# Seventy-one products that nobody reads, put into TensorE's waits, and another order of the last four sums

## The chip, the cores and the metric

The kernel runs on one core of one Trainium2 chip. The metric is the device time of one execution in microseconds. Of the kernel before, three runs were timed: 684.96, 682.72 and 677.54 us, median 682.72 us. One more execution was taken by the hardware profiler and took 680.29 us; its span from the first to the last instruction is 678.6 us. All rows below come from that execution.

## The reference, cut to what matters

1024 tokens of width 512 pass two layers of post-norm blocks, all in float32:

```
x = layernorm(x + attn0(x))   # per token: 32 heads attend to each other (32x32 scores a token)
x = layernorm(x + ffn0(x))    # three 512x512 products with +1/-1 weights, two relus between
x = layernorm(x + attn1(x))   # 32 heads, rotary, causal window of 128 tokens, output product Wo
x = layernorm(x + ffn1(x))    # shared silu expert (width 512) + 2 of 16 routed experts (width 128)
```

`ffn1` adds for each token the shared expert's output and two routed experts' outputs, each weighted by its share. The output is the last layernorm.

## The kernel before, in words

The five engines each run a stream of instructions written out by hand; semaphores order them. A token tile is 128 tokens (T = 8 tiles, two groups of G = 4). TensorE writes to eight PSUM banks, which are handled as rings (class `Ring`, line 50): `fill` waits until the consumer has freed the bank, `filled` waits for the producer, `drained` waits for the consumer.

**First layer.** Attention and feed-forward run over two groups of four tiles. `hidden` (line 475) makes a hidden layer of a group, `last_layer` (line 488) its output. The seam between the layers is the straight list of calls that begins behind `pe.wait_ge(masks_ready, 6)` at line 615: `contexts`, `hidden(0, 1, ...)`, then `last_layer(0, 0, 1, 2)`, which waits for the last hidden piece to be split by VectorE, then `turn_x(0)`, which transposes the normalised tile 0, and so on, with the second layer's projections of the tiles 0 and 1 between.

**Second layer's attention.** The loop over `i` from -1 to 7 and `s` from 0 to 7 (line 644) is a hand-made pipeline. In pass `i` TensorE makes, mixed together: `row_scores(i+1, s)`, from which VectorE takes row maxima (line 1218); `key_scores(i, ...)`, which ScalarE exponentiates (line 1523) and GpSimd masks (lines 1885 and 1888); `weigh(i, ...)` (line 600), which multiplies the weights with the values into bank 5, called `weighing`; `project2(i+2, ...)` (line 529), the projections of a later tile, and `turn_rotated` (line 539) behind VectorE's rotation; `turn_maxima` (line 548), `context_rows` (line 551), `turn_context` (line 559) and `output` (line 566) of tile i-1. The rotated keys and queries of a tile go out to DRAM and come back stacked (SyncE's `relay_rows`, GpSimd's `stack_rows`); `row_scores` of the next tile waits for that transfer. In the passes 6 and 7 there is no tile left to project, and in pass 7 no row scores.

**Passage to the last block.** Behind the loop: `context_rows(V, 7, 1)`, `turn_context`, `output` of tile 7 (12 products), `turn_x3` (line 690; transposes of the third normalised tiles, L354), `logits_turned(0)`, `turn_x3(6, 7)`, `logits_turned(1)` (12 products each, through `product`, L343). ScalarE normalises the tiles in order between.

**Last block.** Shared expert and 31 blocks of routed tokens. The results of the routed blocks go to DRAM and are gathered per tile. For the tiles 4 to 7 the sum is closed in PSUM: `add_routed(t)` (line 804) multiplies a diagonal of shares with the gathered rows (four float32 matmul records a tile, L807), and `down` (line 750) of the last shared item adds three products a tile (L761) and tells `sum_closed`. VectorE then does, in its own order, `last_sum(4)`, `last_sum(5)`, the statistics of both, `last_sum(6)`, rates, statistics of 6, `last_sum(7)` and its statistics; ScalarE normalises (`act ... ACT.Identity`) and SyncE stores.

Of the kernel before, what the change touches and what calls it, by code (L numbers as in the profile page):

```python
# [15 lines left out]
P = 128  # L16
D = 512
DC = D // P
T = 1024 // P
G = 4  # L20
# [59 lines left out]
def build(nc, x, wq, wk, wv, bias, k0, k1, k2, s0, s1, s2, aq, ak, av, ao, gate, experts, shared,  # L80
          rope_c, factor_c, table_c, out, xs, ys):
    with ExitStack() as ctx:
# [256 lines left out]
        def _(pe):  # L339
# [260 lines left out]
            def weigh(i, pairs):  # L600
# [11 lines left out]
                                                  start=(w == 0), stop=(w == nw - 1))  # L612
                mm.then_inc(weighed, 2)

            pe.wait_ge(masks_ready, 6)
            contexts(1, 0, 1)
            hidden(0, 1, 0)
            contexts(1, 2, 3)
            hidden(0, 1, 1, 2, 3)
            last_layer(0, 0, 1, 2)  # L620
            turn_x(0)
            last_layer(0, 3)
# [21 lines left out]
            for i in range(-1, T):  # L644
                t, r, d = i + 2, i + 1, i - 1
                for s in range(8):
                    if r < T:
                        row_scores(r, s)
                    if i >= 0 and (s % 2 == 0 or i >= 1):
                        key_scores(i, 2 * (s // 2), s % 2)  # L650
                    if s < 2 and d >= 0:
                        context_rows(U, d, s)
                    if s < 2 and 2 <= t < T:
                        project2(t, 1 - s)
                    if s == 1 and i >= 0:
                        turn_maxima(i, 1)
                    if s == 2 and 2 <= t < T:
                        turn_rotated(t, 1)
                        project2(t, 2, 0, DC)
                    if s == 3 and 2 <= t < T:  # L660
                        project2(t, 2, DC, 2 * DC)
                        turn_rotated(t, 0)
                    if s == 4 and d >= 0:
                        turn_context(U, U, d)
                    if (i, s) == (-1, 0):
                        project2(1, 2)
                    if i == -1 and s in (1, 3, 4, 5):
                        last_layer(1, (1, 3, 4, 5).index(s))
                    if (i, s) == (-1, 2):
                        turn_x(2)  # L670
                    if (i, s) == (-1, 7):
                        A.drained(pe, ("ffn", T - 1))
                    if s == 5 and r < T:
                        turn_maxima(r, 0)
                    if s == 5 and d >= 0:
                        output(U, R, d, 0, DC)
                    if s == 6 and d >= 0:
                        output(U, R, d, DC, DC)
                    if s == 6 and 2 <= t < T - 1:
                        turn_x(t + 1)  # L680
                    if s == 7 and d >= 0:
                        output(U, R, d, 2 * DC, DC)
                    if i >= 0 and s in (3, 5, 7):
                        weigh(i, s // 2 - 1)
                if i == T - 1:
                    context_rows(V, i, 0)
                if i >= 0:
                    weigh(i, 3)

            def turn_x3(*tiles):  # L690
                for t in tiles:
# [1 line left out]
                    transpose_row(("x3", t), X[:, t, :], x3_ring(t))  # L693

            context_rows(V, T - 1, 1)
            turn_context(V, U, T - 1)
            output(U, R, T - 1)
            turn_x3(*range(T - 2))

# [7 lines left out]
            acc = banks[4:8]  # L707

            pe.wait_ge(gate_ready, 2)
            logits_turned(0)  # L710
            turn_x3(T - 2, T - 1)
            logits_turned(1)
            V.drained(pe, ("logitsT", 1))
            b = V.fill(pe, "logits")
# [35 lines left out]
            def down(k, *which):  # L750
                if ITEMS[k][0] == "shared":
                    _, g, e = ITEMS[k]
                    pe.wait_ge(act_ready, g * SE + e + 1)
                    if g == 1 and e == 0:
                        pe.wait_ge(acc_done, G)
                    (_, dh), (_, dl) = halves(e)
                    hi, lo = (ah[:, k % 2, a, :] for a in range(2))
                    for j in which or range(G):
                        closed = e == SE - 1
                        for n, (l, r) in enumerate(((hi, dh), (hi, dl), (lo, dh))):  # L760
                            mm = nc.tensor.matmul(acc[j][:, :], l[:, j * P:(j + 1) * P], r,  # L761
                                                  start=(e == 0 and n == 0), stop=(closed and n == 2))
                        if g == 1 and closed:
                            mm.then_inc(sum_closed, 1)
                    if not (g == 1 and closed):
                        mm.then_inc(down_done, 1)
                else:
                    b = ITEMS[k][1]
                    A.drained(pe, ("up", k, 0))
                    bank = YBank.fill(pe, ("yblock", b))  # L770
                    product(bank[:, :], [(ab[:, k % 2, :], wblock[b % WB][:, DC * 2 * P:WCOLS])]).then_inc(down_done, 1)
# [35 lines left out]
                    mm = nc.tensor.matmul(acc[t - G][:, :], diagonal[:, TOP * (t - G) + k, :], gathered[:, (TOP * t + k) % YG, :],  # L807
                                          start=False, stop=False)

            for t in range(G, T - 1):  # L810
                add_routed(t)
            down(len(ITEMS) - 1, *range(G - 1))
            add_routed(T - 1)
            down(len(ITEMS) - 1, G - 1)


        @block.sync
# [1169 lines left out]
```

## Time and profile before

| | |
|---|---|
| runs | 684.96, 682.72, 677.54 us; median 682.72 us |
| profiled execution | 680.29 us, span 678.6 us |
| mean granted TensorE clock | 0.958 of full speed |
| TensorE products busy | 595.0 us (88%), 5125 instructions |
| VectorE busy | 397.3 us (59%) |
| ScalarE busy | 274.0 us (40%) |
| GpSimd busy | 221.3 us (33%) |
| DMA | 99.41 MB, mean 147 GB/s |

A time under "busy" is the union of an engine's instructions over the span. TensorE's products are pipelined, so its busy share is not a share of its peak. A granted clock of 1.00 in a window is the upper of TensorE's two levels (2.4 GHz), 0.50 the lower (1.2 GHz); a value between them is a window that contains both.

### The profile page before, as it was taken

The page shows a single profiled execution, that of the slowest core. Times are in us where ns is not written, and L with a number is a line of the kernel's source. Part 1 is how long each engine was busy: PE and PEld are TensorE (multiplying, and loading weights), DVE is VectorE, ACT ScalarE, POOL GpSimd, SP SyncE. Part 2 cuts the span into 40 slices and gives each one's busy share as a digit, 9 for nine tenths or more (in the row PEclk, how much of TensorE's full clock was granted, in tenths as well). Part 3 has the DMA queues.
Part 4 walks back from the last instruction along what each step waited for, and adds up shares of the span by engine and source line. Part 5 has one row for each costly group of instructions (what it writes and reads, how often), then busy time and mean ns, then how long its engine had stood idle before and what let it go on. Part 6 is the DMA issues. An engine that isn't in the chain of part 4 may idle for free.

```text
span 678.6 us, 13479 instructions
## 1 busy us (share of the span) xinstructions
PE 595.0 (88%) x5125; PEld 469.4 (69%) x5125; DVE 397.3 (59%) x1144; ACT 274.0 (40%) x436; POOL 221.3 (33%) x313
## 2 busy tenths in 40 slices
PE   2998999868898988899999998868799999999995
PEld 1987986656676765667777676655377788878783
DVE  3414653796785678668787788743577243322265
ACT  5165118258645345243443534646510122222214
POOL 5001444274500043254453645542002132331071
PEclk9999999989899978889999999868899999999999
DMA  8200110172135535161533616112104589999365
GB/s 308 72 0 18 48 44 23 47 214 91 22 86 172 162 119 168 54 220 49 174 112 109 219 50 238 43 50 103 69 1 163 208 316 373 397 415 396 136 191 181
DMA packets 45680, 99.41 MB, mean 147 GB/s; under 512 B 11760, under 2 KB 18032, under 8 KB 43440
## 3 DMA queue, kind: packets, MB, share of 16 engines
q1 hardware_dynamic: 27280, 56.70, 23.1%
q0 software_dynamic: 12720, 31.61, 14.8%
q10 hardware_dynamic: 5616, 10.23, 4.2%
q8 instruction: 42, 0.69, 0.4%
q14 instruction: 22, 0.18, 0.1%
HBM read 67.96 MB, written 25.95 MB: 138 GB/s over the span
## 4 chain that ended last, share of the span: by engine, by line
PE 62%; DVE 12%; ACT 10%; DMA 8%; issue 5%; POOL 1%; SPq 1%; DVEq 0%; ACTq 0%
PE bank L343 19%; PE bank L524 11%; PE bank L379 9%; DVE FP L940 5%; ACT FP L1523 4%; DMA slots_out<-FP 4%; PE bank L610 4%; PE bank L582 3%; PE bank L595 3%; PE bank L761 2%; PE bank L402 2%; PE bank L390 2%; PE bank L726 1%; DVE kraw L1218 1%; ACT XR L1523 1%
## 5 line engine op out<-in xcount | busy, mean ns | idle before, releaser
L1523 ACT ACTIVATE FP<-bank 128x512 f32<-128x512 f32 (+1 forms) x244 | 138.6, 611 | 273.2 <-PE bank L595 93.4
L1218 DVE CUSTOM_DVE_ANT_0 kraw<-bank,maskb 128x256 bf16<-128x256 f32 (+1 forms) x256 | 88.6, 401 | 34.0 <-PE bank L582 33.9
L524 PE MATMUL bank<-W,XR 128*128 128x512 f32 x348 | 99.1, 427 | 1.6 <-DVE XR L940 1.5
L343 PE MATMUL bank<-FP 128*128 128x128 f32 x558 | 88.8, 312 | 1.6 <-ACT FP L1523 1.4
L379 PE MATMUL bank<-W,XR 128*128 128x512 f32 x288 | 76.4, 415 | 5.2 <-DVE W L940 5.2
L524 PEld LDWEIGHTS bank<-W,XR 128*128 128x128 f32 x348 | 66.2, 201 | 16.3 <-DVE XR L940 2.0
L379 PEld LDWEIGHTS bank<-W,XR 128*128 128x128 f32 x288 | 63.7, 271 | 11.2 <-DVE W L940 5.6
L1919 POOL DMA_INDIRECT FP<-slots_in,index x31 | 29.8, 961 | 124.6 <-PE bank L726 65.1
L343 PEld LDWEIGHTS bank<-FP 128*128 128x128 f32 x558 | 65.5, 192 | 4.0 <-issue 2.1
L1885 POOL TENSOR_SCALAR_AFFINE_SELECT FP<-FP 128x512 f32<-128x512 f32 x64 | 39.6, 642 | 87.0 <-ACT FP L1523 87.0
L940 DVE TENSOR_TENSOR FP<-FP,bank 128x128 f32<-128x128 f32 (+1 forms) x39 | 14.4, 369 | 63.3 <-ACT FP L1523 47.5
L343 PE MATMUL bank<-RP,W 128*128 128x512 f32 x192 | 45.8, 394 | 3.5 <-DVE FP L940 3.5
L1888 POOL TENSOR_SCALAR_AFFINE_SELECT FP<-FP 128x512 f32<-128x512 f32 x56 | 38.9, 719 | 23.2 <-ACT FP L1523 23.1
L343 PEld LDWEIGHTS bank<-RP,W 128*128 128x128 f32 x192 | 35.7, 188 | 11.9 <-issue 1.8
L1845 POOL DMA_DIRECT2D RPF<-FP x64 | 31.6, 501 | 34.1 <-PE bank L415 23.0
L1460 DVE COPY FP<-bank 128x512 f32<-128x512 f32 x31 | 21.4, 691 | 30.3 <-PE bank L726 30.3
L940 DVE TENSOR_TENSOR XR<-bank,XR 128x512 fp32r<-128x512 f32 x27 | 21.4, 807 | 29.3 <-ACT XR L1523 29.2
L610 PE MATMUL bank<-FP 128*17 128x128 f32 x960 | 36.5, 300 | 0.2
L610 PEld LDWEIGHTS bank<-FP 128*17 128x17 f32 x960 | 25.8, 105 | 10.1 <-issue 4.6
L582 PE MATMUL bank<-RP,QS 64*128 64x256 f32 x160 | 21.2, 342 | 11.1 <-DVE hmax L1218 7.8
L595 PE MATMUL bank<-QS,RP 64*128 64x128 f32 x320 | 24.9, 276 | 4.5 <-ACT FP L1523 2.5
L582 PEld LDWEIGHTS bank<-RP,QS 64*128 64x128 f32 x160 | 13.1, 195 | 22.4 <-DVE hmax L1218 11.1
(177 smaller groups left out, 975.5 us busy)
## 6 DMA issues: line engine op xcount, KB each, us to landing
FP<-in_experts_dram SPq DMA_DIRECT2D x31, 768.0 KB, 10.1
slots_out<-QS SPq DMA_DIRECT2D x48, 256.0 KB, 2.9
RP<-slots_out POOLq DMA_DIRECT2D x8, 1024.0 KB, 5.4
slots_out<-FP ACTq DMA_DIRECT2D x31, 256.0 KB, 8.7
QS<-slots_out POOLq DMA_DIRECT2D x5, 1024.0 KB, 7.2
XR<-slots_out POOLq DMA_DIRECT2D x3, 1024.0 KB, 7.2
FP<-in_shared_dram SPq DMA_DIRECT2D x4, 768.0 KB, 4.3
RPF<-FP POOLq DMA_DIRECT2D x64, 34.0 KB, 1.7
```

Of the source, the lines that this page charges most:

```text
L343: mm = nc.tensor.matmul(bank, lhs, rhs, start=(n == 0), stop=(n == len(terms) - 1))
L379: mm = nc.tensor.matmul(b[:, :], *terms[m], start=(m == 0), stop=(m == 3 * DC - 1))
L524: mm = nc.tensor.matmul(b[:, :], *terms[n], start=(n == 0), stop=(n == len(terms) - 1))
L582: mm = nc.tensor.matmul(both[a][:, m, :], qS[i % 3][half(a, KS), pr, :], kS[half(a, KS), slots, pr, :], start=True, stop=True)
L595: mm = nc.tensor.matmul(both[a][:, m * P:(m + 1) * P], kS[half(a, KS), (i - w) % 4, pr, :], qS[i % 3][half(a, KS), pr, :], start=True, sto ...
L610: mm = nc.tensor.matmul(weighing[32 * q:32 * q + HD + 1, (h // 4 % 4) * P:(h // 4 % 4 + 1) * P], vaug[:, (i - w) % 4, head(h), :], PT[hg % ...
L940: return nc.vector.tensor_tensor(o, a, b, op)
L1218: ins = nc.vector.tensor_tensor_reduce(masked[:, 2 * (f % 2) + m, 0:n], b[:, m, :], maskb[:, m0:m0 + n], 1.0, -BIG, ALU.add, ALU.max, hmax ...
L1523: return nc.scalar.activation(o, i, func, **kw)
L1845: nc.gpsimd.dma_start(vdiag[k % 3][32 * g:32 * g + 32, 272 * g:272 * g + 272].rearrange("p (s d) -> p s d", s=CH), vT[32 * g:32 * g + 32, ...
L1885: ins = nc.gpsimd.affine_select(out=pt, in_=pt, compare_op=ALU.is_ge, fill=0.0, base=0, pattern=[[0, 4], [1, P]], channel_multiplier=-1)
L1888: ins = nc.gpsimd.affine_select(out=pt, in_=pt, compare_op=ALU.is_ge, fill=0.0, base=-1, pattern=[[0, 4], [-1, P]], channel_multiplier=1)
```

## The change

A helper `keep_warm(bank, count)` issues `count` products of the bf16 identity (128x128) with the bf16 masks (128x384) into a bank. Nothing reads them, and they raise no semaphore. They are called at these places of TensorE's stream:

- 8 ahead of `last_layer(0, 0, 1, 2)`, behind a wait for the last `shift` of the first attention,
- 4 at the head of the steps (-1, 7) and (0, 0) of the loop, 12 behind pass 0,
- in pass 6, 4 in step 1 and 5 at the head of step 2; in pass 7, 4 in step 1 and 5 at the heads of the steps 3 and 4; each of these behind a wait for VectorE's `add_output(i-2)`,
- 3 and 6 around `turn_context` of tile 7, 6 ahead of `logits_turned(0)` and 5 ahead of `logits_turned(1)`.

At the end, the order `add_routed(4, 5, 6)`, `down(0, 1, 2)`, `add_routed(7)`, `down(3)` becomes `add_routed(4, 5)`, `down(0, 1)`, `add_routed(6)`, `down(2)`, `add_routed(7)`, `down(3)`. The parentheses in `for j in (which or range(G))` change nothing.

```diff
--- before.py
+++ after.py
@@ -612,11 +612,17 @@
                                                   start=(w == 0), stop=(w == nw - 1))
                 mm.then_inc(weighed, 2)
 
+            def keep_warm(bank, count):
+                for _ in range(count):
+                    nc.tensor.matmul(bank[:, 0:3 * P], identb[:, :], maskb[:, :], start=True, stop=True)
+
             pe.wait_ge(masks_ready, 6)
             contexts(1, 0, 1)
             hidden(0, 1, 0)
             contexts(1, 2, 3)
             hidden(0, 1, 1, 2, 3)
+            C.drained(pe, ("scores", 2 * NCH - 1))
+            keep_warm(weighing, 8)
             last_layer(0, 0, 1, 2)
             turn_x(0)
             last_layer(0, 3)
@@ -644,12 +650,23 @@
             for i in range(-1, T):
                 t, r, d = i + 2, i + 1, i - 1
                 for s in range(8):
+                    if (i, s) in ((-1, 7), (0, 0)):
+                        keep_warm(weighing, 4)
+                    if (i, s) == (T - 2, 2):
+                        R.drained(pe, ("wo", i - 2))
+                        keep_warm(R.banks[0], 5)
+                    if i == T - 1 and s in (3, 4):
+                        R.drained(pe, ("wo", i - 2))
+                        keep_warm(R.banks[0], 5)
                     if r < T:
                         row_scores(r, s)
                     if i >= 0 and (s % 2 == 0 or i >= 1):
                         key_scores(i, 2 * (s // 2), s % 2)
                     if s < 2 and d >= 0:
                         context_rows(U, d, s)
+                    if i >= T - 2 and s == 1:
+                        R.drained(pe, ("wo", i - 2))
+                        keep_warm(R.banks[0], 4)
                     if s < 2 and 2 <= t < T:
                         project2(t, 1 - s)
                     if s == 1 and i >= 0:
@@ -686,6 +703,9 @@
                     context_rows(V, i, 0)
                 if i >= 0:
                     weigh(i, 3)
+                if i == 0:
+                    R.drained(pe, ("qkv", 2, 2))
+                    keep_warm(R.banks[0], 12)
 
             def turn_x3(*tiles):
                 for t in tiles:
@@ -693,7 +713,9 @@
                     transpose_row(("x3", t), X[:, t, :], x3_ring(t))
 
             context_rows(V, T - 1, 1)
+            keep_warm(weighing, 3)
             turn_context(V, U, T - 1)
+            keep_warm(weighing, 6)
             output(U, R, T - 1)
             turn_x3(*range(T - 2))
 
@@ -707,8 +729,10 @@
             acc = banks[4:8]
 
             pe.wait_ge(gate_ready, 2)
+            keep_warm(weighing, 6)
             logits_turned(0)
             turn_x3(T - 2, T - 1)
+            keep_warm(weighing, 5)
             logits_turned(1)
             V.drained(pe, ("logitsT", 1))
             b = V.fill(pe, "logits")
@@ -755,7 +779,7 @@
                         pe.wait_ge(acc_done, G)
                     (_, dh), (_, dl) = halves(e)
                     hi, lo = (ah[:, k % 2, a, :] for a in range(2))
-                    for j in which or range(G):
+                    for j in (which or range(G)):
                         closed = e == SE - 1
                         for n, (l, r) in enumerate(((hi, dh), (hi, dl), (lo, dh))):
                             mm = nc.tensor.matmul(acc[j][:, :], l[:, j * P:(j + 1) * P], r,
@@ -807,11 +831,12 @@
                     mm = nc.tensor.matmul(acc[t - G][:, :], diagonal[:, TOP * (t - G) + k, :], gathered[:, (TOP * t + k) % YG, :],
                                           start=False, stop=False)
 
-            for t in range(G, T - 1):
+            add_routed(G)
+            add_routed(G + 1)
+            down(len(ITEMS) - 1, 0, 1)
+            for t in (G + 2, G + 3):
                 add_routed(t)
-            down(len(ITEMS) - 1, *range(G - 1))
-            add_routed(T - 1)
-            down(len(ITEMS) - 1, G - 1)
+                down(len(ITEMS) - 1, t - G)
 
 
         @block.sync
```

## Rows read from the trace of the kernel before

**Rows 1.** The profile's part 4, whole span: share of the ending chain by engine
```profile
PE 62%; DVE 12%; ACT 10%; DMA 8%; issue 5%; POOL 1%; SPq 1%; DVEq 0%; ACTq 0%
```

**Rows 2.** Windows view: stretch, length, busy us of five engines, PEclk, DMA share, GB/s
```profile
181.20:184.60 3.40, 3.23 (x8) 2.56 (x9) 1.24 (x5) 2.95 (x5) 3.40 (x4) 0.51 0.00 0
...
246.00:252.90 6.90, 6.90 (x26) 5.00 (x26) 4.70 (x17) 6.82 (x7) 4.94 (x2) 0.51 0.00 0
...
276.80:280.20 3.40, 3.40 (x12) 2.90 (x11) 1.85 (x11) 1.09 (x2) 1.22 (x2) 0.50 0.02 5
...
297.20:300.60 3.40, 3.40 (x36) 1.93 (x35) 1.12 (x7) 0.38 (x1) 1.73 (x3) 0.51 0.91 296
...
447.40:461.10 13.70, 10.24 (x100) 7.23 (x98) 3.76 (x3) 4.84 (x9) 7.36 (x10) 0.50 0.31 88
```

**Rows 3.** Timeline, 172 to 192 us: start, length, engine, line, operation, count, [idle before]
```profile
181.37 7.29 PE L343 MATMUL bank<-RP,XR 128*128 128x512 f32 x24 [2.08 <-DVE XR L940]
...
183.16 2.94 ACT L1523 ACTIVATE X<-X,offset,rstd 128x512 f32<-128x512 f32 x4 [0.44 <-DVE offset L1080]
...
186.75 0.29 ACT L1523 ACTIVATE std<-mv,epst 128x1 f32<-128x1 f32 x1 [0.65 <-DVE mv L968]
```

**Rows 4.** Timeline, 244 to 306 us, TensorE and VectorE
```profile
245.90 0.65 PE L582 MATMUL bank<-RP,QS 64*128 64x256 f32 x4 [1.09 <-DVE hmax L1218]
...
247.45 5.49 PE L524 MATMUL bank<-W,XR 128*128 128x512 f32 x12
...
250.31 0.66 DVE L967 BATCH_NORM_STATS2 st<-X 128x6 f32<-128x512 f32 x1
...
253.42 0.42 DVE L1218 CUSTOM_DVE_ANT_0 kraw<-bank,maskb 128x256 bf16<-128x256 f32 x1 [2.23 <-PE bank L582]
```

**Rows 5.** Timeline of TensorE alone, 256 to 300 us
```profile
275.93 0.50 PE L582 MATMUL bank<-RP,QS 64*128 64x256 f32 x4 [2.71 <-DMA QS<-slots_out]
...
277.58 4.24 PE L524 MATMUL bank<-W,XR 128*128 128x512 f32 x12
...
283.00 2.99 PE L524 MATMUL bank<-W,XR 128*128 128x512 f32 x12
```

**Rows 6.** Timeline of TensorE alone, 405 to 500 us
```profile
424.94 0.51 PE L582 MATMUL bank<-RP,QS 64*128 64x256 f32 x4
...
428.57 1.91 PE L610 MATMUL bank<-FP 128*17 128x128 f32 x32
...
435.14 1.07 PE L610 MATMUL bank<-FP 128*17 128x128 f32 x32
...
453.47 1.12 PE L595 MATMUL bank<-QS,RP 64*128 64x128 f32 x8 [1.77 <-DMA QS<-QS]
...
457.11 2.08 PE L524 MATMUL bank<-W,XR 128*128 128x512 f32 x4
...
471.77 4.42 PE L524 MATMUL bank<-W,XR 128*128 128x512 f32 x12 [1.48 <-DVE XR L940]
...
481.69 4.46 PE L343 MATMUL bank<-RP,XR 128*16 128x512 f32 x12 [1.59 <-DVE RP L940]
...
488.70 2.94 PE L343 MATMUL bank<-RP,XR 128*16 128x512 f32 x12 [1.69 <-DVE RP L940]
```

**Rows 7.** Timeline of ScalarE in the passage, 470 to 500 us
```profile
476.66 1.09 ACT L1523 ACTIVATE RP<-bank 128x512 fp32r<-128x512 f32 x2 [0.81 <-PE bank L354]
```

**Rows 8.** Timeline of the end, 630 to 678.6 us
```profile
661.59 5.31 PE L807 MATMUL bank<-FP 128*128 128x512 f32 x12
...
666.34 2.65 PE L761 MATMUL bank<-W,XR 128*128 128x512 f32 x9
...
667.64 1.38 DVE L940 TENSOR_TENSOR X<-X,bank 128x512 f32<-128x512 f32 x2 [2.69 <-PE bank L761]
...
672.34 0.65 DVE L940 TENSOR_TENSOR X<-X,bank 128x512 f32<-128x512 f32 x1
...
675.30 0.81 ACT L1523 ACTIVATE X<-X,offset,rstd 128x512 f32<-128x512 f32 x1 [0.43 <-DVE offset L1080]
```

## The prediction

> **What bounds the kernel now.** First the shares of the ending chain: TensorE holds 62% of it, no other engine more than 12% [rows 1]. A hole of TensorE counts only where the chain passes through what follows it. Second the windows view, by granted clock. The reader is to see that at five places, from the layers' seam to the passage, the clock stands at its lower level, 1.2 GHz (0.50; 0.51 is a window that catches a little of the upper), for 3.4 to 13.7 us, while TensorE is busy most of the stretch [rows 2]. Third the timelines: the same 12 products take 2.99 us at the upper level and 5.49, 4.24, 4.42 us when a low stretch covers them wholly or in part [rows 4 to 6]. Ahead of the low stretches lie waits: 2.08 us at the seam [rows 3], 1.09 us ahead of the loop's first pass [rows 4], 2.71 us for the stacked queries [rows 5], 1.77, 1.48 and 1.59 us further on [rows 6]. So the waits cost twice: once as waits, and again as slow products behind them. The change aims at the second. Last, the end: three tiles' routed products stand ahead of the first closed sum [rows 8].
>
> **Price of an unread product.** No row has this shape (128x128 by 384 columns, bf16). The nearest is the one of 512 columns: 2.99/12 = 0.25 us [rows 5], at the low clock 5.49/12 = 0.46 us [rows 4]. Scaled by 384/512: 0.19 and 0.34 us, estimates; the upper ends are the unscaled ones, the lower end is nothing, if they hide. I take 0.19, as the shape is nearest to that row. 71 products are 13.5 us of TensorE; all of it has to lie in waits.
>
> **Seam, 8 products.** 8 x 0.19 = 1.5 us into a wait of 2.08 us for VectorE [rows 3]: hidden. The wait added for the scores' bank was met long before. If the clock holds, 24 products fall from 7.29 to 2 x 2.99 = 5.98 us. But tile 0's root stands on ScalarE behind four normalisations that end at 183.16 + 2.94 = 186.10, and ran at 186.75 [rows 3]. So ScalarE is late next: -0.65 us, between 0 and 7.29 - 5.98 = -1.31.
>
> **Ahead of pass 0, 4 and 4.** 0.75 us each, the second into a wait of 1.09 us for VectorE's maxima [rows 4], the first into the like wait one step earlier: hidden. The projection behind it falls from 5.49 to 2.99, 2.50 us. VectorE's four statistics, the last starting at 250.31 and ending about 251.2, are late next; its row maxima then start at 251.2 in place of 253.42 [rows 4]: -2.2, between 0 and -2.5. That leads through rotation and DRAM to the next tile's scores, so it is kept.
>
> **Behind pass 0, 12.** 2.2 us into 2.71 us of waiting for the stacked queries [rows 5]: hidden at the upper clock, over by 12 x 0.34 - 2.71 = 1.4 us at the lower. The wait for the bank that ScalarE drains is met. Gain if the clock holds: 4.24 - 2.99 = 1.25 on the projection, more on the transposes beside it. -1.0, between +1.4 and -1.7, near the good end because the low stretch starts only at 276.8 [rows 2].
>
> **Pass 6, 4 and 5.** The five stand ahead of row scores that started at 424.94 with no wait before them [rows 6]. All that is behind them on TensorE, and VectorE's maxima, waits 5 x 0.19 = 0.94 us. On the other side 32 weighted products fall from 1.91 to 1.07 [rows 6], with some tenths on the scores around them. Net -0.2, between +1.7 (low clock, 5 x 0.34) and -1.1.
>
> **Pass 7, 4, 5 and 5.** They lie in waits for VectorE, ScalarE and the maxima's transfer; the last keeps 1.77 us [rows 6]. The transfer's time doesn't change. Behind it, four output products (2.08 against 2.99 x 4/12 = 1.0) and 32 weighted ones (1.91 to 1.07, the same shape) would run at the upper clock: -1.9 at most, 0 if the transfer's wait, only partly filled, drops the clock again. I take -1.2, nearer to the good end, because here 13.7 us lie low [rows 2] and only one wait remains.
>
> **Passage, 3, 6, 6 and 5.** 6 x 0.19 = 1.1 us into 1.48, 1.59 us, and 0.94 into 1.69 [rows 6]; the three lie ahead of the transposes, in VectorE's division. The output product falls from 4.42 to 2.99, but ScalarE, late next, is still normalising seven tiles and waited only 0.81 us for the transposes [rows 7]: -0.8. The first logits fall from 4.46 to 2.94 [rows 6], all on the chain: -1.5. Together -2.3, between 0 and -2.9.
>
> **The last sums.** A tile's routed products are 5.31/3 = 1.77 us, a tile's three closing ones about 0.7 [rows 8]. Tiles 4 and 5 now close behind two routed tiles instead of three, 1.8 us earlier; TensorE's last sum closes when it did, at about 671.4. VectorE's first two sums move from 667.64 to 665.9 [rows 8], and their statistics end about when the third sum closes. The last sum, taken at 672.34 behind VectorE's queue, is then taken when it closes, and ScalarE's last normalisation moves from 675.30 by about as much, plus the rates it no longer waits for: -1.2, between -0.9 and -1.5. No gather is asked for earlier; no DMA, and nothing on SyncE's or GpSimd's queue, moves.
>
> **The sum.** 0.65 + 2.2 + 1.0 + 0.2 + 1.2 + 2.3 + 1.2 = 8.75; 680.29 - 8.75 = 671.5 us. The profiled execution lies 2.4 us below the median of the three runs (682.72); the four average 681.4, 1.1 above it. Waits and low stretches won't fall the same way in each execution, so I add 1.0: 672.5 us.
>
> **Rivals.** *Clock kept in some of the waits only.* A low stretch at 297.2 [rows 2] comes from the middle of a pass, where nothing is added, so low stretches can arise from shorter waits than those filled. With half of the seam, pass and passage terms (7.55/2 = 3.8) and the last sums' 1.2, 680.29 - 5.0 + 1.0 gives 676.3. For: 1.77 us of transfer stays open. Against: the filled waits are the longest at these places.
>
> *Unread products don't hold the clock at all* (the change then doesn't do what it says). Left are the last sums, -1.2, and the five products in the way, +0.9: 680.0 us, with the added 1.0 us 681.0. For: ahead of the fall at 481.6 TensorE ran only the tiles' transposes, identity products too, and the clock fell. Against: between these transposes it also waited 1.59 us [rows 6]. The Trainium skill, "TensorE: Matmul & The Clock Gate", Part 4, says that a transpose in TensorE's transpose mode is not counted as busy in the way a product is; if products of the identity fell under it, this rival's time would come out, but the added instructions are ordinary products.
>
> *Slower: the unread products overflow their waits at the low clock.* Its place is each wait, above all pass 0 and pass 6. At 0.34 us a piece the overflow is 1.4 behind pass 0, 1.7 in pass 6, 8 x 0.34 - 2.08 = 0.6 at the seam, two times 0.3 ahead of pass 0, and 0.6 + 0.4 in the passage: 5.3, less 1.2 for the last sums: 684.4, with the 1.0 us 685.4. At the unscaled 0.46 us it is 2.8, 2.3, 1.6, 1.5 and 1.3 + 1.2: 10.7 - 1.2 over, 690.8. It decides once a product lasts longer than wait over count, 2.71/12 = 0.23 us behind pass 0; at the upper clock 0.19 stays under it.
>
> **Numbers.** Forecast 0.58, partly kept 0.25, not at all 0.10, slower 0.07. The forecast's own range goes from all good ends (1.31 + 2.5 + 1.7 + 1.1 + 1.9 + 2.9 + 1.5 = 12.9, so 668.4 with the 1.0) to half of them lost (676.3). With the runs' own spread of some us it is 666 to 676.3. The range 666 to 680 also takes in the partly kept case; what is left out is the slower and the not-at-all case. A measurement of this kernel can tell about 1% from no change, 6.8 us of 682.72, that is 675.9 and 689.5. Faster by over 1%: the forecast but for its slow edge, 0.55, and 0.05 of the partly kept: 0.60. Slower by over 1%: the upper end of the third rival, 0.04. Within: 0.36.
>
> **What would show it.** Right: 12 products in about 3 us behind the seam, ahead of pass 0, in the output and in the first logits; no window at 0.50 there; row maxima starting about 2.2 us sooner after the statistics; the first of the last sums about 1.8 us ahead of the third closing. Wrong: unread products of 0.34 us or more, scores in pass 1 waiting for TensorE and not for the transfer, low windows as many as before, or pass 6 longer by 0.9 us.

## The result, and the profile after

In paired runs the changed kernel took 678.67 us (median of 20 runs, 673.39 to 686.84), the kernel before 680.37 us (median of 20, 676.78 to 687.08). The ratio of the two is 0.9951, with a 95% interval of 0.9930 to 0.9972; disturbed runs are left out of it, and the medians of all runs lie 1.7 us apart. 0.0049 of 682 us is 3.3 us. A second set of paired runs (e8 below) gave 0.9985, that is 1.0 us, and the two sets together 0.9965, 2.4 us. The sum of the prediction was 8.75 us. The direction was right and the size was not: the forecast said a gain of more than 1%, and the change gives half a per cent or less in both sets. The profiled execution of the changed kernel took 680.67 us, its span is 678.9 us, and its mean granted clock 0.975 against 0.958.

The profile's part 4, shares of the ending chain by engine (answers [rows 1]):

```profile
PE 57%; DVE 15%; ACT 11%; DMA 8%; issue 6%; POOL 2%; SPq 1%; another core or an unknown queue 0%; DVEq 0%; ACTq 0%; POOLq 0%
```

TensorE is still the bound, with 5 points less of the chain. The windows view of the changed kernel, columns as in [rows 2]:

```profile
181.20:187.70 6.50, 5.74 (x24) 4.43 (x24) 4.20 (x11) 5.60 (x9) 5.02 (x4) 1.00 0.29 61
246.00:252.90 6.90, 6.90 (x39) 5.26 (x37) 6.62 (x26) 6.59 (x7) 5.45 (x3) 1.00 0.00 0
274.50:282.00 7.50, 7.50 (x48) 5.99 (x45) 5.39 (x26) 2.17 (x4) 2.45 (x4) 1.00 0.00 0
447.40:453.40 6.00, 2.16 (x17) 1.26 (x17) 0.00 (x0) 1.05 (x3) 2.10 (x5) 1.00 0.34 120
453.70:467.30 13.60, 13.52 (x103) 9.29 (x104) 3.92 (x5) 5.43 (x9) 5.18 (x8) 0.50 0.18 60
472.90:489.90 17.00, 14.56 (x79) 8.92 (x79) 9.56 (x20) 11.80 (x18) 0.00 (x0) 1.00 0.34 124
```

The first three windows and the last are the seam, pass 0 (twice) and the passage. All stand at the upper level, 2.4 GHz, where [rows 2] had 0.50 in parts of the first three. The fourth and fifth are pass 7: the transfer's wait at the upper level with TensorE busy for 2.16 of 6.00 us, and then 13.6 us at the lower level. In [rows 2] the low stretch of pass 7 was as long, 13.7 us, but it lay over the wait (TensorE busy 10.24 us). Now it lies over work (13.52 us). So the low clock was not removed from pass 7; against that first trace it was moved to where it costs more. Where it lies is not fixed in the kernel before either: in a second trace of it (e5 below) the clock stands low from 448.0 to 468.5 us, over the wait and the work behind it.

TensorE's timeline of the changed kernel, columns as in [rows 3]; L617 is the unread product:

```profile
179.72 1.47 PE L617 MATMUL bank<-maskb,identb 128*128 128x384 bf16 x8
181.96 5.76 PE L343 MATMUL bank<-RP,XR 128*128 128x512 f32 x24 [0.77 <-DVE XR L965]
...
246.67 3.01 PE L524 MATMUL bank<-W,XR 128*128 128x512 f32 x12
...
270.69 3.10 PE L617 MATMUL bank<-maskb,identb 128*128 128x384 bf16 x12
...
274.95 2.99 PE L524 MATMUL bank<-W,XR 128*128 128x512 f32 x12
...
419.78 0.97 PE L617 MATMUL bank<-maskb,identb 128*128 128x384 bf16 x5
420.68 0.51 PE L582 MATMUL bank<-RP,QS 64*128 64x256 f32 x4
...
423.67 1.07 PE L610 MATMUL bank<-FP 128*17 128x128 f32 x32
...
431.26 1.91 PE L610 MATMUL bank<-FP 128*17 128x128 f32 x32
...
447.32 0.99 PE L617 MATMUL bank<-maskb,identb 128*128 128x384 bf16 x5
451.68 0.66 PE L595 MATMUL bank<-QS,RP 64*128 64x128 f32 x8 [3.37 <-DMA QS<-QS]
...
454.86 2.07 PE L524 MATMUL bank<-W,XR 128*128 128x512 f32 x4
456.86 1.91 PE L610 MATMUL bank<-FP 128*17 128x128 f32 x32
...
472.96 3.02 PE L524 MATMUL bank<-W,XR 128*128 128x512 f32 x12 [0.51 <-DVE XR L965]
...
481.42 2.93 PE L343 MATMUL bank<-RP,XR 128*16 128x512 f32 x12 [0.47 <-DVE RP L965]
```

The seam's 24 products fell from 7.29 us [rows 3] to 5.76, the projection ahead of pass 0 from 5.49 [rows 4] to 3.01, the one behind it from 4.24 [rows 5] to 2.99, the output and the first logits from 4.42 and 4.46 [rows 6] to 3.02 and 2.93. In pass 6 the row scores start right behind the five unread products. The 32 weighted products behind them, 1.91 us at 428.57 in [rows 6], take 1.07 us; the next 32, 1.07 us at 435.14 there, take 1.91 us. In pass 7 the last five end at about 448.3, and 3.37 us of the transfer's wait stay open, more than the 1.77 us in [rows 6]. Behind it the four output products and the 32 weighted ones take 2.07 and 1.91 us, as slow as before.

The end, all engines (answers [rows 8]):

```profile
653.04 5.60 PE L343 MATMUL bank<-RP,W 128*128 128x512 f32 x24
...
660.18 0.60 ACT L1548 ACTIVATE FP<-bank 128x512 f32<-128x512 f32 x1 [11.77 <-remote]
...
661.21 3.60 PE L831 MATMUL bank<-FP 128*128 128x512 f32 x8
...
664.68 0.69 DVE L965 TENSOR_TENSOR FP<-FP,bank 128x512 f32<-128x512 f32 x1 [2.26 <-remote]
...
665.86 0.69 DVE L965 TENSOR_TENSOR XR<-FP,XR 128x512 fp32r<-128x512 f32 x1
...
666.61 1.66 PE L785 MATMUL bank<-W,XR 128*128 128x512 f32 x6 [1.80 <-DVE XR L965]
...
675.66 0.81 ACT L1548 ACTIVATE X<-X,offset,rstd 128x512 f32<-128x512 f32 x1 [0.43 <-DVE offset L1105]
```

The first line holds the last shared item's 24 products; the first 12 end half way, at 655.84. ScalarE's silu on them starts at 660.18, 4.3 us behind, although ScalarE had been idle for 11.77 us. VectorE's product of the silu with the other 12 products' result starts at 664.68, after 2.26 us of idling; the silu had ended 3.90 us and the 24 products 6.03 us before, so VectorE too was released late. VectorE's split of the result ends at 666.55, and only then can the first sum be closed; TensorE waits 1.80 us for it.

### The profile page after: what moved, and what is told of

It is laid out like the page before. It is cut to its first block, busy times and chain, and to the rows that moved or that the text cites. A ratio compares the mean times of both kernels' runs of the same rounds, so it can differ in the third digit from the quotient of the medians.

```text
span 678.9 us, 13620 instructions
## 1 busy us (share of the span) xinstructions
PE 599.9 (88%) x5196; PEld 469.7 (69%) x5196; DVE 397.4 (59%) x1144; ACT 273.6 (40%) x436; POOL 221.9 (33%) x313
## 4 chain that ended last, share of the span: by engine, by line
PE 57%; DVE 15%; ACT 11%; DMA 8%; issue 6%; POOL 2%; SPq 1%; another core or an unknown queue 0%; DVEq 0%; ACTq 0%; POOLq 0%
PE bank L343 16%; PE bank L524 10%; PE bank L379 10%; DVE FP L965 5%; ACT FP L1548 5%; DMA slots_out<-FP 4%; PE bank L610 4%; PE bank L582 3%; PE bank L595 3%; DVE kraw L1243 2%; PE bank L402 2%; PE bank L785 2%; PE bank L390 2%; DVE XR L965 1%; ACT XR L1548 1%
## 5 line engine op out<-in xcount | busy, mean ns | idle before, releaser
L524 PE MATMUL bank<-W,XR 128*128 128x512 f32 x348 | 95.8, 416 | 0.6 <-DVE XR L965 0.5
L379 PE MATMUL bank<-W,XR 128*128 128x512 f32 x288 | 77.7, 420 | 5.2 <-DVE W L965 5.2
L524 PEld LDWEIGHTS bank<-W,XR 128*128 128x128 f32 x348 | 63.5, 193 | 14.5 <-DVE XR L965 1.2
L379 PEld LDWEIGHTS bank<-W,XR 128*128 128x128 f32 x288 | 64.3, 271 | 11.9 <-DVE W L965 5.6
L595 PEld LDWEIGHTS bank<-QS,RP 64*128 64x128 f32 x320 | 22.6, 196 | 8.9 <-DMA QS<-QS 4.9
```

The lines of the kernel that those rows point to most:

```text
L379: mm = nc.tensor.matmul(b[:, :], *terms[m], start=(m == 0), stop=(m == 3 * DC - 1))
L524: mm = nc.tensor.matmul(b[:, :], *terms[n], start=(n == 0), stop=(n == len(terms) - 1))
L595: mm = nc.tensor.matmul(both[a][:, m * P:(m + 1) * P], kS[half(a, KS), (i - w) % 4, pr, :], qS[i % 3][half(a, KS), pr, :], start=True, sto ...
```

## What each part does to its stage

20 traces, of the two kernels and of the variants below, hold the same VectorE instructions in the same stages. The time from one of them to the next gives each stage by itself, free of what happens elsewhere. Means are over the traces that lack or have the products of that stage; the boundaries are named by their start in the kernel before.

| stage (start to end before, us) | without | with, as in the change | difference | predicted |
|---|---|---|---|---|
| seam (172.2 to 235.0) | 62.29 (5 traces, 61.93 to 62.83) | 61.93 (15, 61.88 to 61.97) | -0.36 | -0.65 |
| ahead of and behind pass 0 (235.0 to 301.2) | 64.48 (5, 62.22 to 66.32) | 61.17 (15, 59.93 to 63.44) | -3.3 | -3.2 |
| pass 6 (406.1 to 436.7) | 32.18 (14, 30.58 to 33.40) | 33.02 (5, 31.98 to 35.19) | +0.8 | -0.2 |
| pass 7 (436.7 to 464.8) | 29.36 (10, 27.75 to 30.63) | 30.45 (3, 29.45 to 31.25) | +1.1 | -1.2 |
| passage (464.8 to 500.3) | 35.42 (5, 35.05 to 35.73) | 32.74 (15, 32.50 to 33.70) | -2.7 | -2.3 |

In the two traces of the changed kernel the passage takes 33.66 and 33.70, because pass 7's low stretch reaches into it: -1.7 there. With +0.4 for the last sums (below) the stages add up to -0.36 - 3.3 + 0.8 + 1.1 - 1.7 + 0.4 = -3.1 us, against 3.3 us measured in the first set of paired runs and 1.0 in the second. The stages from 301 to 406 us, with no edit in them, took 103.90 to 107.14 us, so one trace says little about a microsecond; hence the means.

## The experiments

Ratios are to the kernel before on the same chip, with 95% intervals. Each diff is against the kernel before or the kernel named.

**The parts one at a time.** The new order of the last sums alone (e1), the products of the passes 6 and 7 alone (e2), those of the seam and pass 0 alone (e3), those of the passage alone (e4).

```diff
 # e1: the last hunk of the change alone
+            add_routed(G); add_routed(G + 1); down(len(ITEMS) - 1, 0, 1)
 # e2: alone
+                    if (i, s) == (T - 2, 2): ... keep_warm(R.banks[0], 5)
+                    if i == T - 1 and s in (3, 4): ... keep_warm(R.banks[0], 5)
+                    if i >= T - 2 and s == 1: ... keep_warm(R.banks[0], 4)
 # e3: alone
+            keep_warm(weighing, 8)      # seam
+                    if (i, s) in ((-1, 7), (0, 0)): keep_warm(weighing, 4)
+                if i == 0: ... keep_warm(R.banks[0], 12)
 # e4: alone, the four calls of the passage
+            keep_warm(weighing, 3)
...
```

> The kernel before with the new order of the last four sums alone, no unread products. As predicted: the sums are worth 1.2 us, 0.9 to 1.5, so a ratio of 0.998; the first two sums are taken 1.8 us sooner against the close of the third, the last normalisation about 1.2 us sooner against it. Rival (the order gains nothing, because VectorE or ScalarE is late there for another reason, as in the trace of the changed kernel, where the last shared item reached VectorE 1.9 us later): ratio 1.000 within 0.1%, and in this trace too the first closing product waits for VectorE.

> The kernel before with the unread products of the passes 6 and 7 alone (4 and 5, then 4, 5 and 5). As predicted: 1.4 us faster (0.2 and 1.2), ratio 0.998. Rival, from the changed kernel's trace (there TensorE waited 3.37 us for the maxima's transfer behind the last five, and the clock then stood low from 453.5 to 467 us): the products end before the transfer does, the clock falls all the same, and the five ahead of the row scores cost 0.8 us: 0 to 1.5 us slower, ratio 1.000 to 1.002, with a low stretch of 7 us or more behind the transfer.

> The kernel before with the unread products at the seam, ahead of pass 0 and behind it alone (8, 4, 4, 12). As predicted: 0.65 + 2.2 + 1.0 = 3.85 us faster, ratio 0.994; 12 products in about 3 us behind the seam and ahead of pass 0. Rival (the time is regained there, as the two traces show, but is given back later, in the stage of the routed blocks where the DMA engines are full): 0 to 2 us faster, ratio 0.997 to 1.000, with the lead over the kernel before still 3 us or more at the logits and lost by the last routed block.

> The kernel before with the unread products of the passage alone (3, 6, 6 and 5). As predicted: 0.8 + 1.5 = 2.3 us faster, ratio 0.997. Rival (given back in the stage of the routed blocks): ratio 0.999 to 1.000, with the output product and the first logits near 3 us each in the trace all the same.

Measured: e1 1.0018 (0.9985 to 1.0051), e2 1.0009 (0.9976 to 1.0041), e3 0.9949 (0.9920 to 0.9978), e4 0.9943 (0.9907 to 0.9978). So the seam and pass 0 give 3.5 us and the passage 3.9; the other two parts give nothing, where the prediction had 1.2 and 1.4 us for them.

**The kernels again, and the change without the suspects.** The kernel before once more, for a second trace (e5); the change without the passes 6 and 7 and with the old order (e6); the same with the new order (e7); the change itself on that chip (e8).

```diff
 # e6 and e7, against the change
-                    if (i, s) == (T - 2, 2): ... keep_warm(R.banks[0], 5)
-                    if i == T - 1 and s in (3, 4): ... keep_warm(R.banks[0], 5)
-                    if i >= T - 2 and s == 1: ... keep_warm(R.banks[0], 4)
 # e6 too
-            add_routed(G); add_routed(G + 1); down(len(ITEMS) - 1, 0, 1)
+            for t in range(G, T - 1): add_routed(t)
+            down(len(ITEMS) - 1, *range(G - 1))
```

> The kernel before, unchanged, for its trace on the chip of the experiments. Theory (the last shared item is late for VectorE in any kernel; the first trace of before is the exception): ScalarE's last silu starts 3 us or more behind the first half of its 24 products, as in the traces of the changed kernel and of all four experiments. Rival (the lateness is something the changes brought): it starts within 0.5 us of them, as in the first trace of before.

> The changed kernel without the unread products of the passes 6 and 7 and with the old order of the last sums: the seam, pass 0 and the passage alone. Theory (those two parts gain nothing, and the gains of the others add): 3.5 + 3.9 = 7.4 us faster than before, ratio 0.989. Rival (the gains don't add, because a later stage absorbs them): 3.3 us as for the whole change, ratio 0.995.

> The changed kernel without the unread products of the passes 6 and 7 alone; the new order of the sums stays. Theory (the order costs, as TensorE now waits for the last shared item without the third tile's routed products to fill the wait): 1 us slower than the same with the old order of the sums, ratio 0.990 to 0.991. Rival (the order gains 1.2 us as predicted): 0.987. If the passes 6 and 7 are what the change lost, it is 2 us or more faster than the changed kernel.

> The changed kernel itself, beside the others on the same chip: ratio 0.995 as before. If the passes 6 and 7 and the sums gain nothing, it is 0.002 to 0.006 above the kernel without both; if the gains of the parts don't add, it equals that.

Measured: e6 0.9917 (0.9888 to 0.9946), e7 0.9958 (0.9927 to 0.9989), e8 0.9985 (0.9960 to 1.0009). Less is more here: with three of the five kinds of edit left the kernel is faster than with all. e7 lies above both of its expectations, and e8 above its own. In e5 the kernel before showed the silu 8.9 us behind its products, so that lateness isn't the change's doing; the trace on which [rows 8] rest was the exception.

**Pass 7's wait filled.** e12 is e6 again. e10 adds to it pass 7's products, with 22 in place of 5 in the transfer's wait. e11 adds to e10 pass 6's products, the five behind the scores of the step and not ahead of them. e14 is e10 on another chip.

```diff
 # e10, against e12
+                    if i == T - 1 and s in (3, 4):
+                        R.drained(pe, ("wo", i - 2))
+                        keep_warm(R.banks[0], 5 if s == 3 else 22)
+                    if i == T - 1 and s == 1: ... keep_warm(R.banks[0], 4)
 # e11, against e10
-                    if i == T - 1 and s == 1:
+                    if i >= T - 2 and s == 1:
+                    if (i, s) == (T - 2, 2):      # behind row_scores and key_scores
+                        keep_warm(R.banks[0], 5)
```

> Seam, pass 0 and passage products and the old order of the last sums, none in passes 6 and 7, a second time beside the two kernels that build on it. If the earlier ratio of 0.992 holds on this chip: 0.989 to 0.995. If that was chance: nearer to the ratio of the seam and pass 0 alone, 0.995 or more.

> Seam, pass 0 and passage products, the old order of the last sums, none in pass 6; in pass 7 4, 5 and 22 products, the 22 in the wait for the transfer of the pair's scores (22 by 0.16 to 0.17 us is 3.6 us, against waits of 2.8 to 3.4 us left open). Theory that the open part of that wait drops the clock: the low stretch of 13 to 18 us in pass 7 is gone or under 4 us, and the time is 1.5 to 3 us below that of the run without pass 7's products on this chip (ratio to the kernel before near 0.988 against 0.992). Rival, that the products in these passes delay the scores as much as the clock gives back: within 0.5 us of it. Second rival, that they only delay: 1 us or more above it.

> As the kernel with 4, 5 and 22 products in pass 7, and in pass 6 4 products at step 1 and 5 behind the row and key scores of step 2 instead of ahead of them. Theory that pass 6's products cost only by standing ahead of the row scores: 0.5 to 1.5 us below the run without them. Rival, that pass 6's holes are left open by other waits all the same: no low stretch less in pass 6 than without them, and the time within 0.5 us.

> Seam, pass 0 and passage products, the old order, none in pass 6, and 4, 5 and 22 in pass 7, a second time on another chip. If the earlier 0.984 holds: 0.980 to 0.988. If those six runs were lucky: nearer to the 0.992 of the run without pass 7's products, 0.989 or more.

Measured: e12 0.9924 (0.9893 to 0.9955), e10 0.9842 (0.9803 to 0.9881), e11 0.9898 (0.9866 to 0.9931), e14 0.9861 (0.9809 to 0.9913). TensorE's timeline of e10:

```profile
448.24 3.75 PE L617 MATMUL bank<-maskb,identb 128*128 128x384 bf16 x22
452.68 0.66 PE L595 MATMUL bank<-QS,RP 64*128 64x128 f32 x8 [0.70 <-DMA QS<-QS]
...
455.86 1.20 PE L524 MATMUL bank<-W,XR 128*128 128x512 f32 x4 [0.53 <-DVE XR L961]
456.99 1.07 PE L610 MATMUL bank<-FP 128*17 128x128 f32 x32
```

The wait is down to 0.70 us, and output and weighted products take 1.20 and 1.07 us in place of 2.07 and 1.91. The windows view of the same kernel:

```profile
453.70:467.30 13.60, 11.03 (x152) 7.74 (x150) 5.73 (x13) 8.64 (x15) 6.24 (x8) 1.00 0.18 60
```

The same stretch of 13.6 us, now at the upper level. Over the seven traces with the 22 products pass 7 takes 28.23 us on average (27.06 to 31.44), 1.1 less than without any and 2.2 less than with the change's. e10's gain on e12 by the ratios, 5.6 us, is more than this stage gave and than the 1.5 to 3 us expected. The low clock isn't kept away in each execution, though; the windows view of e14, whose wait was filled in the same way (0.80 us left):

```profile
453.30:466.90 13.60, 13.43 (x103) 9.19 (x104) 3.92 (x5) 5.55 (x9) 5.29 (x8) 0.50 0.18 60
```

Pass 6's products don't pay: moved out of the way (e11) pass 6 took 32.66 us, within what it takes without any, and the kernel was no faster than e10, against the expectation of 0.5 to 1.5 us.

**The change with its suspects mended.** e13 is the change with 22 products and the old order; e15 with 22 products and the new order.

```diff
 # e13 and e15, against the change
-                        keep_warm(R.banks[0], 5)
+                        keep_warm(R.banks[0], 5 if s == 3 else 22)
 # e13 too: the last sums as before
```

> The change with two edits: 22 products in place of 5 in pass 7's transfer wait, and the old order of the last sums; pass 6's 4 and 5 stay where the change puts them. Theory that the open transfer wait and the new order are the two steps that failed: near the run without pass 6's products beside it, ratio 0.983 to 0.989. Rival, that pass 6's products ahead of the row scores are a third loss: 2 us or more (0.003) above the run without them.

> The change with one edit alone: 22 products in place of 5 in pass 7's transfer wait, the new order of the sums kept. Theory that this wait, left open, cost pass 7 its gain: 2 to 4 us below the changed kernel (ratio 0.990 to 0.994 against 0.995 to 0.9985), and no low stretch over 4 us in pass 7. Against the same kernel with the old order, beside it, the new order should cost 2 to 3 us again (0.003 to 0.005); rival for that: within 1 us, so that the earlier difference of 0.9958 to 0.9917 was chance.

Measured: e13 0.9928 (0.9889 to 0.9967), e15 0.9877 (0.9813 to 0.9940; four runs stand behind it). The one edit of e15 takes the change from 0.9951 and 0.9985 to 0.9877, and its trace has no low stretch in pass 7: the open transfer wait is what cost pass 7 its gain. As the rival expected, e13 is above e14, its neighbour without pass 6's products (0.9928 against 0.9861), and its trace shows the most of any in pass 6, 35.19 us. But 1.5 us of that were lost ahead of the unread products (the first of them starts 18.62 us into the stage, against 17.04 to 17.14 in the other traces with them), the intervals overlap, and e15, which has these products too, is not above e14; what they cost beyond giving nothing stays open.

**The new order once more, and why the last item is late.** e17 is e10 with the new order, e18 is e10. e9 and e16 are one kernel: e12 with GpSimd's gathers of the routed results held back until the last shared item's products are done.

```diff
 # e17, against e18
-            for t in range(G, T - 1): add_routed(t)
-            down(len(ITEMS) - 1, *range(G - 1))
+            add_routed(G); add_routed(G + 1); down(len(ITEMS) - 1, 0, 1)
...
 # e9 and e16, against e12, on GpSimd ahead of the gathers
+            A.filled(p, ("up", len(ITEMS) - 1, 1))
```

> The kernel with seam, pass 0 and passage products and 4, 5 and 22 in pass 7 (none in pass 6), with the new order of the last sums; beside it the same kernel with the old order. Theory: with the item's last silu late behind the gathers, the new order leaves TensorE waiting 1.5 to 2.6 us for the first closing product where the old one fills that with a tile's routed products, and a third pair shows it slower by 0.5 to 2.5 us (ratios apart by 0.001 to 0.004). Rival, the forecast's own: faster by about 1.2 us. Second rival: the waits at the end of either order are equally long, and the two are within 0.5 us.

> The same kernel with the old order, for the third time: 0.981 to 0.989 of the kernel before, as in the two sets of six runs.

> Seam, pass 0 and passage products, the old order of the last sums, and GpSimd's gathers of the routed results held back until the last shared item's 24 products are done. The kernel is longer by this (some 10 to 25 us, since the gathers then come late), so only one reading counts: ScalarE's last silu against the first 12 of the item's 24 products. Theory that the gathers' transfers delay it: the silu starts within 0.5 us of the 12th product's end and idles on that release. Rival, that the lateness comes from elsewhere: the silu is again 3 us or more behind the 12th product.

> The kernel with GpSimd's gathers of the routed results held back until the last shared item's 24 products are done, a second look; again only the last silu counts. Theory that the gathers delay its release: it starts within 0.5 us of the 12th product's end, as it did the first time, against 3.6 to 9.6 us behind it in twelve of the thirteen traces with the gathers in place. Rival, that the first look was the odd one, as the first trace of before was: 3 us or more behind.

Measured: e17 0.9916 (0.9883 to 0.9949), e18 0.9907 (0.9873 to 0.9942). That is no difference, and e18 missed the 0.981 to 0.989 expected of it. With e1 against before (+0.0018), e7 against e6 (+0.0041) and e15 against e13 (-0.0051) there are four comparisons; weighted by their intervals, and taken as independent, they give +0.0016, about +1 us, with a half-width of some 1.5 us. That excludes the 1.2 us of gain that was forecast, but not that the order costs nothing. The traces say more than the times. From the end of VectorE's split of the last item to the end of ScalarE's last normalisation the old order takes 9.50 to 9.54 us in nine traces with a late item (9.89 and 10.29 in two more), the new order 9.90 to 9.92 us in four, among them both of the changed kernel, and 11.50 and 11.56 in two more in which closing products took 2.13 and 2.76 us for six in place of 1.65. So the new order costs 0.4 us in its plain form, and 0.8 us in the mean of these traces (10.45 against 9.62). TensorE's timeline in e17:

```profile
656.31 3.60 PE L828 MATMUL bank<-FP 128*128 128x512 f32 x8
...
661.64 1.65 PE L782 MATMUL bank<-W,XR 128*128 128x512 f32 x6 [1.73 <-DVE XR L962]
```

and in e18:

```profile
656.19 5.31 PE L828 MATMUL bank<-FP 128*128 128x512 f32 x12
661.57 2.35 PE L782 MATMUL bank<-W,XR 128*128 128x512 f32 x9
```

Both close the first sum 661.6 us into the span, since both wait for the same split; the old order has a third tile's routed products done by then, the new one has them still ahead.

On the gathers: the kernels with their usual place show the silu 2.7 to 9.7 us behind its 12 products in 17 of 18 traces; the first trace of the kernel before is the 18th. With the gathers held back it came on time in both (688.62 and 692.90 us, one execution each). ScalarE and TensorE in e16:

```profile
650.45 5.60 PE L343 MATMUL bank<-RP,W 128*128 128x512 f32 x24
...
653.37 0.60 ACT L1538 ACTIVATE FP<-bank 128x512 f32<-128x512 f32 x1 [7.56 <-PE bank L343]
```

Half of the 5.60 us ends at 653.25. So the gathers, or VectorE's sums of the gathered rows that run with them, delay it. That they do is shown, and that one trace was on time with gathers in place says that they don't always. The traces also show what is late: TensorE's signals and not its products. In the changed kernel TensorE starts its next products at 658.49, right behind the 24, but the semaphore by which it tells that each half is done is recorded at 660.15 and 664.49, 4.3 and 5.8 us behind the halves' ends; in e16 both come within 0.1 us. Over the 17 traces the second signal comes 5.6 to 7.5 us late, whether the silu was 2.7 or 9.7 us late, and in 15 of them it is this signal that releases VectorE's product, 0.4 to 5.3 us after the silu's end (in e3 and e11 it is the silu). So the second signal, more than the silu, makes the split late. By which path the gathers hold a signal back isn't shown.

## Why the prediction was right or wrong, step by step

**Price of an unread product.** 0.19 us taken, 0.17 measured (22 in 3.75 us in e10). At the lower level 0.34 was taken, and 0.34 fits: the 12 behind pass 0 took 3.10 us in the changed kernel, of which 2.1 at 0.50 (to 272.8 us); the other 1.0 us holds 5.9 products at 0.17, which leaves 6.1 for the 2.1 us.

**Seam, ahead of and behind pass 0.** Right: 0.65 + 2.2 + 1.0 = 3.85 us predicted, 3.7 by stages, 3.5 by e3. The seam is about half its term, because the low stretch there does not arise in each execution: in three of five traces without the products the stage took 61.9 us as well. Row maxima start at 250.74 in place of 253.42 [rows 4], as forecast:

```profile
250.74 0.39 DVE L1243 CUSTOM_DVE_ANT_0 kraw<-bank,maskb 128x256 bf16<-128x256 f32 x1
```

**Pass 6.** No gain came: -0.2 predicted, +0.8 by stages. The delay was priced rightly (five in 0.97 us, ahead of the row scores). The gain set against it came too, and was not kept: the 32 weighted products behind the row scores take 1.07 us in all six traces with products here and 1.91 us in all 14 without, but the next 32 take 1.42 to 1.91 us in those six, against 1.07 to 1.14 us in seven of the 14 and 1.53 to 1.91 in the other seven. The step that failed is that nothing behind was expected to slow down. The size is uncertain, with 14 traces from 30.58 to 33.40 without the products; without e13, whose 1.5 us were lost earlier, the stage would be +0.3. That the trace of [rows 6] had the fastest of these passes, 30.58, could not be known from it.

**Pass 7.** This term failed most: -1.2 predicted, +1.1 by stages, 2.3 us of the sum. The prediction named the condition, "0 if the transfer's wait, only partly filled, drops the clock again", and then took a value near the other end because only one wait remained. That one wait decides. The bound "0" was wrong too: in the two traces of the change the low stretch lies over the work behind the wait, and the stage takes 31.25 and 30.64 us, against 29.41 to 30.14 in the six traces that have the products of the seam and pass 0 and none here. (e2, with pass 7's products and neither of those, took 29.45; the four traces without any of them took 27.75 to 30.63.)

Nor does the wait keep its 1.77 us, and "The transfer's time doesn't change" failed. VectorE's cast of the last maxima, which the transfer carries, in the timeline of the kernel before:

```profile
446.87 0.28 DVE L1232 CAST QS<-bank 32x128 fp32r<-32x128 f32 x1 [0.45 <-PE bank L548]
```

and of the changed kernel:

```profile
443.86 0.28 DVE L1257 CAST QS<-bank 32x128 fp32r<-32x128 f32 x1 [0.45 <-PE bank L548]
```

From its end to the scores that the transfer releases (453.47 in [rows 6], 451.68 above) it is 6.32 us before and 7.54 after. It is 6.31 to 6.47 us in all five traces without the products of the seam and pass 0, and 6.95 to 7.84 in all 15 with them; why is not shown. With them and none in pass 7 the wait is 2.77 to 3.36 us (six traces), without either 1.44 to 1.97 (four). In the change TensorE, at the upper clock, also comes to it 1.3 us sooner, counted from the start of the stage, so that 0.99 us were filled and 3.37 left. The prediction priced the parts as if they didn't touch each other, and here they do.

**Passage.** Right: -2.3 predicted, -2.7 by stages, -3.9 by e4's times. In the change it is only -1.7, cut by pass 7.

**Last sums.** Failed in sign: -1.2 predicted, +0.4 by traces. The step went by [rows 8], where the item is ready on time, so that routed products set when the first sum closes. In 17 of the 18 traces with the gathers in their place TensorE's signals for the item are late, VectorE's split sets it, and the routed products that the old order puts ahead are free filling. The count fits its one trace (no run shows the new order with the item on time), and the trace was the odd one.

**The sum and the cases.** Of 8.75 us, 3.1 came by stages: 0.3 missing at the seam, 1.0 in pass 6, 2.3 in pass 7, 0.6 in the passage, 1.6 in the last sums, 0.1 more at pass 0. The added 1.0 us for scatter was right in kind. The rival "clock kept in some of the waits only" had the mechanism of pass 7, but halved terms that came whole, and kept the last sums. "Not at all" is refuted by e3, e4 and e10. For it the Trainium skill was cited ("TensorE: Matmul & The Clock Gate", Part 4: a transpose in transpose mode isn't counted as busy as a product is). These ordinary products of the identity held the clock, as 2.7 us in the passage and 3.3 us at pass 0 show; the rule does not reach them. "Slower" fell, though its price at the lower level was right: the products ran at it only in part of one place, behind pass 0.

**The better kernel.** Seam, pass 0, passage, pass 7 with 22, the old order, pass 6 untouched: 0.9842, 0.9861 and 0.9907 in three sets, 0.9875 (half-width 0.0023) weighted, 8.5 us under the kernel before and about 6 us under the changed one (0.9965, half-width 0.0016, from its two sets).

## What to carry to other kernels

Unread products paid here where they left little of a wait open: 0.77 us at the seam, 0.51 and 0.47 in the passage, 0.26 to 0.80 in pass 7 with 22 products, there in six of seven traces. Where 2.77 and 3.37 us stayed open, the low clock lay over the work behind, and the stage took longer than with none. Pass 6 shows that work sped up at one place can be lost to a low stretch at the next. An order of work that pays only if another engine's signal is on time needs more than one trace that shows it on time. Price each stage between two instructions that every variant has, over several traces, since a stage without any edit scatters by 3 us here.

## What was not expected of the hardware

ScalarE's start on a bank that TensorE had finished came 2.7 to 9.7 us late in 17 of 18 traces in which gathers ran beside it, and within 0.2 us of the products' end when they were held back; TensorE's own signal was recorded that late, while its next products started on time. The low clock in pass 7 is not decided by the waits that the trace shows alone: ahead of the point where they part, e10 and e14 have waits of 0.70 and 0.74 us and of 0.80 and 0.73 us, and one ran the next 13.6 us at 1.00, the other at 0.50.
